# A GCN layer in one stage by slot, and movers found by comparing all pairs

**Trace summary.** How to read it: one execution, slowest core, us unless ns; L and a number is a source line. 1 busy time by engine, 2 the same in 40 slices (tenths; PEclk the granted TensorE clock), 3 DMA queues, 4 the chain that set the end, 5 groups by cost and what they waited for, 6 DMA issues and landing times. The chain is left out here.

```text
span 3226.3 us, 47724 instructions
## 1 busy us (share of the span) xinstructions
PE 2661.2 (82%) x13893; PEld 1437.7 (45%) x13893; DVE 1783.5 (55%) x3993; ACT 1490.4 (46%) x2158; POOL 1351.1 (42%) x2421
## 2 busy tenths in 40 slices
PE   0025669778797999799996988979999999899976
PEld 0025533333343444344453545655555555444444
DVE  7625657656764874489764443425555556423234
ACT  3216746433432442245432774546666666432152
POOL 3664568858632332156543541113333333300136
PEclk9999988989999999999997998999999999999985
DMA  5418956646744784466644322222222233300148
GB/s 166 147 50 256 289 178 213 198 131 154 181 121 128 181 197 116 128 209 218 200 143 149 92 84 79 67 81 99 98 98 98 98 118 131 119 1 22 48 167 349
DMA packets 390005, 451.65 MB, mean 140 GB/s; under 512 B 202419, under 2 KB 228388, under 8 KB 387165
## 3 DMA queue, kind: packets, MB, share of 16 engines
q1 hardware_dynamic: 359870, 369.76, 37.0%
q0 software_dynamic: 29984, 80.02, 8.5%
HBM read 190.68 MB, written 217.75 MB: 127 GB/s over the span
## 5 line engine op out<-in xcount | busy, mean ns | idle before, releaser
L217 PE MATMUL s_ps_z<-s_w,slots 128*128 128x512 f16 x2844 | 647.8, 383 | 64.7 <-DMA s_bias<-in_L_gnn_b 43.1
L217 PEld LDWEIGHTS s_ps_z<-s_w,slots 128*128 128x128 f16 (+1 forms) x2844 | 277.7, 99 | 391.6 <-issue 48.2
L1352 ACT ACTIVATE s_g<-s_g,s_rn 128x512 f32<-128x512 f32 x237 | 170.3, 718 | 304.2 <-POOL s_rn L1231 304.0
L2019 PE MATMUL u_ps_o<-u_w,u_uT 128*128 128x512 f32 x632 | 288.5, 599 | 0.3 <-DVE u_uT L1890 0.3
L1281 DVE SCALAR_TENSOR_TENSOR s_g<-s_ps_z,s_f,s_bias 128x512 f32<-128x512 f32 x237 | 177.4, 748 | 195.2 <-PE s_ps_z L217 186.0
L1231 POOL TENSOR_TENSOR s_rn<-s_em,minus_half 128x1 f32<-128x1 f32 x237 | 171.9, 726 | 212.5 <-DVE s_em L1296 206.5
L2001 PE MATMUL u_ps_z<-slots,u_w 128*128 (+2 forms) x1920 | 236.1, 273 | 0.0
L2127 PE MATMUL z_ps_z<-slots,z_w 128*128 128x512 f16 (+1 forms) x960 | 210.1, 378 | 7.2 <-DMA z_w<-split_root 7.2
L2001 PEld LDWEIGHTS u_ps_z<-slots,u_w 128*128 128x128 f16 x1920 | 173.5, 98 | 37.5 <-issue 0.4
L707 DVE BATCH_NORM_STATS2 u_ny_st<-u_ps_o 128x6 f32<-128x512 f32 x79 | 54.7, 693 | 212.7 <-PE u_ps_o L2019 212.7
L734 ACT ACTIVATE u_h<-u_x,u_n_sh,u_n_rs 128x512 f32<-128x512 f32 x79 | 64.2, 813 | 229.2 <-POOL u_n_sh L729 229.2
(11 more groups left out here) (362 smaller groups left out, 5652.5 us busy)
## 6 DMA issues: line engine op xcount, KB each, us to landing
h_rows<-s_g SPq DMA_DIRECT2D x158, 256.0 KB, 2.3
x_rows<-r_x SPq DMA_DIRECT2D x79, 256.0 KB, 2.9
s_x<-x_rows SPq DMA_DIRECT2D x79, 256.0 KB, 2.9
x_rows<-s_x SPq DMA_DIRECT2D x79, 256.0 KB, 2.0
h_rows<-s_h SPq DMA_DIRECT2D x79, 256.0 KB, 2.4
u_x<-x_rows SPq DMA_DIRECT2D x79, 256.0 KB, 2.9
x_rows<-u_x SPq DMA_DIRECT2D x79, 256.0 KB, 2.1
h_rows<-u_h SPq DMA_DIRECT2D x79, 256.0 KB, 2.3
```

Of the source, the lines that this page charges most:

```text
L217: ins = nc.tensor.matmul(out_ap, a(c), w[:, part * size + c * n:part * size + (c + 1) * n], start=first and c == 0 and m == 0, stop=stop a ...
L1352: nc.scalar.activation(g[b][:, :], g[b][:, :], ACT.Relu, scale=rn[v.buf(2)][:, 0:1]).then_inc(s_h, 1)
L2019: ins = nc.tensor.matmul(ps_o[b][:, :], ut_tile(v, c), w4[:, c * D:(c + 1) * D], start=False, stop=c == C - 1)
```

**Timings so far.**

| what | value |
|---|---|
| time, median of 3 runs | 3239.72 us (3235.13 to 3242.54) |
| the profiled execution: time, span | 3228.05 us, 3226.3 us |
| busy share of the span | PE 82%, DVE 55%, ACT 46%, POOL 42% |
| preparation: edge records / in-degree / movers / movers read / homes scattered by GpSimd | 47 to 77 / 91 to 134 / 150 to 178 / 186 to 211 / 214 to 239 us |
| VectorE and ScalarE in preparation: rank compares | 13 to 41 us, 10 each of 2.82 and 2.38 us |
| `gcn_project`: first norm factor to last product | 253 to 416 us, 79 tiles |
| `gcn_finish`: first transpose to last product with `W_lin` | 426 to 672 us, 59 tiles and then 20 of the zone |
| mean of one in the GCN stages: bn_stats, residual, fp16 low half (VectorE) | 0.69, 0.685, 0.675 us |
| mean of one: norm applied, high half (ScalarE) | 0.81, 0.60 us |
| mean of one in `gcn_finish`: power, other three norm factors (GpSimd) | 0.567, 0.2 us each |

**Reference program.**

```python
x (10000, 512); src, dst (2500,), sorted by dst; edge_attr (2500, 64)
h = relu(layernorm(x))                      # layer 0: GCN
deg = segment_sum(1, dst) + 1               # with a loop at each node
norm = rsqrt(deg)[row] * rsqrt(deg)[col]
hw = h @ W_conv                             # 512 -> 128
agg = segment_sum(hw[row] * norm, col)      # edges and loops
x = x + (agg + b_conv) @ W_lin + b_lin      # 128 -> 512
h = relu(layernorm(x)); x = x + sage(h)     # layer 1: three SAGE layers
h = relu(layernorm(x)); x = x + edge_mlp(h) # layer 2
h = relu(layernorm(x)); x = x + bn_sage(h)  # layer 3
```

**Change tried.** Preparation: the in-degree table in HBM (a scatter of 20 columns, a load) is gone. A zone node is a mover where no edge ends at it; that is counted with passes over all 2500 destinations, 13 of the 20 columns on VectorE and 7 on ScalarE, two passes each. Tile numbers come from one rounding instead of 19 chained compares; the weight maxima move behind the edge bookkeeping, and their reduction over partitions goes through TensorE; the weight split is interleaved with the selection matrices, of which ScalarE now scales two thirds. GCN: one stage works in order of slots, in pairs of tiles, zone first for the projection and last for the finish. x rows are gathered once from the input and stay in SBUF; the projection is an fp32 product, stored as rows of 128 that are already scaled by the source's degree; the norm factors are formed for two tiles at a time; `b_conv @ W_lin` is folded into the bias. The slots of nodes are scattered and those of sources read here, not in the first SAGE layer.

```diff
@@ prepare, gpsimd: taken out
-                for t in range(ET):
-                    nc.gpsimd.indirect_dma_start(
-                        cnt_d[:, :], bass.IndirectOffsetOnAxis(ap=put_u[:, t:t + 1], axis=0),
-                        last_n[:, t:t + 1], None, bounds_check=N - 1, oob_is_err=False).then_inc(s_cntin, 16)
...
-                pool.wait_ge(s_cntin, 16 * ET)
-                nc.gpsimd.dma_start(zone_cnt[:, :], cnt_d[ZONE_NODE:N, :].rearrange("(p a) o -> p (a o)", a=ET))\
-                    .then_inc(s_zone, 16)
@@ prepare, scalar and vector: movers
+                for t in range(ZQ, ET):
+                    for k, col in enumerate((under_id, over_id)):
+                        nc.scalar.activation(junk_s[:, :], row_f, ACT.Sign, bias=col[:, t:t + 1],
+                                             accum_out=above[k][:, t:t + 1]).then_inc(s_above, 1)
+                        act.wait_ge(s_above, 2 * (t - ZQ) + k + 1)
...
+                for t in range(ZQ):
+                    link(nc.vector.tensor_scalar(out=junk_v[:, :], in0=row_f, scalar1=zone_id[:, t:t + 1], scalar2=0.0,
+                                                 op0=ALU.is_equal, op1=ADD, accum_out=in_zone[:, t:t + 1]))
@@ the fused stage (new): gpsimd
+                for g in range(AHEAD):
+                    gather(g)
+                for s in range(STEPS):
+                    if s + AHEAD < PAIRS_ALL:
+                        gather(s + AHEAD)
+                    of_rows(s, 0, factors)
+                    of_end(s, FINISH, factors1)
+                    if 0 <= s - FIRST_SLOT < ET:
+                        zone_slots(s - FIRST_SLOT)
+                        home_slots(s - FIRST_SLOT)
+                    if 0 <= s - FIRST_SOURCE < ET // 3 + 1:
+                        for e in range(3 * (s - FIRST_SOURCE), min(3 * (s - FIRST_SOURCE) + 3, ET)):
+                            source_slot(e)
...
+                    if s >= PAIRS_ALL + 2:
+                        first = 2 * (s - PAIRS_ALL - 2) + (2 if s > PAIRS_ALL + 2 else 0)
+                        for e in range(first, min(2 * (s - PAIRS_ALL - 2) + 4, ET)):
+                            gather_edges(e)
@@ vector
+                for s in range(STEPS):
+                    of_end(s, FINISH, lambda q: carry(q, 0))
+                    of_end(s, FINISH, lambda q: diagonal(q, 0))
+                    of_end(s, FINISH, lambda q: carry(q, 1))
+                    of_end(s, FINISH + 2, lo)
+                    of_rows(s, 0, lambda g: moments(g, 0))
+                    of_rows(s, 2, rows_out)
+                    of_rows(s, 0, lambda g: moments(g, 1))
+                    of_end(s, FINISH, lambda q: diagonal(q, 1))
+                    of_end(s, FINISH, lambda q: residual(q, 0))
+                    of_end(s, FINISH, lambda q: residual(q, 1))
@@ scalar
+                for s in range(STEPS):
+                    of_rows(s, 1, lambda g: normed(g, 0))
+                    of_rows(s, 1, lambda g: normed(g, 1))
+                    of_rows(s, 2, projected)
+                    of_end(s, FINISH, lambda q: convolved(q, 0))
+                    of_rows(s, 1, lambda g: turned(g, 0))
+                    of_rows(s, 1, lambda g: turned(g, 1))
+                    of_end(s, FINISH + 1, lambda q: normed1(q, 0))
+                    of_end(s, FINISH, lambda q: convolved(q, 1))
+                    of_end(s, FINISH + 1, lambda q: normed1(q, 1))
+                    of_end(s, FINISH + 1, hi)
@@ tensor
+                for s in range(STEPS):
+                    of_rows(s, 2, project)
+                    of_end(s, FINISH, lambda q: carry(q, 0))
+                    of_rows(s, 1, lambda g: turn(g, 0))
+                    of_end(s, FINISH, lambda q: convolve(q, 0))
+                    of_rows(s, 1, lambda g: turn(g, 1))
+                    of_end(s, FINISH, lambda q: carry(q, 1))
+                    of_rows(s, 2, rows)
+                    of_end(s, FINISH, lambda q: convolve(q, 1))
+                    of_end(s, FINISH, lambda q: linear(q, 0))
+                    of_end(s, FINISH + 1, lambda q: turn1(q, 0))
+                    of_end(s, FINISH, lambda q: linear(q, 1))
+                    of_end(s, FINISH + 1, lambda q: turn1(q, 1))
```

More of the change, by code:

```diff
@@ L254, in prepare @@
             sel = slots[:, sel_at:sel_at + ET * SELW]
[L255 to L258, removed]
+            jrow_at = sel_at + ET * SELW
+            assert jrow_at + P <= (NT - 1) * D
+            VEC = 2 * D // 16
+            vec = sb(ctx, "w_vec", [VEC, 16])
+            vec_part = [sb(ctx, f"w_vec_part{m}", [VEC, 16], BF16) for m in range(3)]
             col_i = sb(ctx, "g_col_i", [P, EQ], I32)
@@ L278, in prepare @@
             is_last, last_n, first_j = (three[:, k * ET:(k + 1) * ET] for k in range(3))
[L279 to L289, removed]
+            (dcol, weight_mean, weight_gcn, degree, half, vacated, target, before, order, node_f, slot_f) = (
+                sb(ctx, f"g_{n}", [P, ET]) for n in (
+                    "dcol", "weight_mean", "weight_gcn", "degree", "half", "vacated", "target", "before", "order", "node_f", "slot_f"))
+            order_u, mover_u, home_i = (sb(ctx, f"g_{n}", [P, ET], I32) for n in ("order_u", "mover_u", "home_i"))
+            mover_f = sb(ctx, "g_mover_f", [P, ET])
+            in_zone, zone_id, is_mover, mover_before, mover_order, under_id, over_id = (
+                sb(ctx, f"g_{n}", [P, ET]) for n in ("in_zone", "zone_id", "is_mover", "mover_before",
+                                                     "mover_order", "under_id", "over_id"))
+            above = [sb(ctx, f"g_above{k}", [P, ET]) for k in range(2)]
+            mx_col = sb(ctx, "w_mx_col", [NU, 1])
+            mx_diag = sb(ctx, "w_mx_diag", [NU, NU])
+            jrow = slots[:, jrow_at:jrow_at + P]
             tri = sb(ctx, "g_tri", [P, P])
@@ L301, in prepare @@
+            zid, made, s_max, s_maxT, s_diag, s_all, s_exp, s_up, s_hi, s_lo = sems(
+                "w", "zid made max maxT diag all exp up hi lo")
             loaded = [sem(f"w_in{n}") for n in range(NU)]
             stored = pair("w", "out", 4)
[L303 to L309, removed]
+            (s_in, s_blank, s_cast, s_key, s_sign, s_zones, s_above, s_col, s_tri, s_ready, s_init, s_rec, s_recs, s_dcol,
+             s_lineT, s_line, s_ends, s_lines, s_three, s_flag, s_mflag, s_order, s_morder, s_movers, s_ranks,
+             s_mover_out, s_mover_in, s_home, s_node_out, s_degree, s_dis, s_link, s_base, s_selT, s_turn, s_sel, s_selout, s_vec, s_vecpart, s_vecout, s_bn,
+             s_bnT) = sems(
+                "g", "in blank cast key sign zones above col tri ready init rec recs dcol lineT line ends lines three flag "
+                "mflag order morder movers ranks moverout moverin home nodeout degree dis link base selT turn sel selout vec vecpart vecout bn "
+                "bnT")
@@ L424, in _ @@
                         zone_id[:, t:t + 1], None, bounds_check=ZONE - 1, oob_is_err=False).then_inc(s_mover_out, 16)
+                pool.wait_ge(s_degree, 1)
+                nc.gpsimd.tensor_tensor(out=dis_dst[:, :], in0=degree[:, :], in1=half[:, :], op=POW).then_inc(s_dis, 1)
                 pool.wait_ge(s_ranks, 1)
@@ L496, in _ @@
                                              scalar2=0.5 * (E - 1), op0=MUL, op1=ADD))
[L497 to L500, removed]
-                                                        op0=ALU.is_ge, op1=ADD))
@@ L597, in _, with low_half @@
                 dve.wait_ge(s_up, 2)
-                for k, (n, name, c0, m) in enumerate(jobs):
+                dve.wait_ge(s_dis, 1)
+                link(nc.vector.tensor_tensor(out=weight_gcn[:, :], in0=dis_dst[:, :], in1=is_last, op=MUL))
+                def low_half(k):
+                    n, name, c0, m = jobs[k]
                     dve.wait_ge(s_hi, k + 1)
@@ new lines, in gcn_layer, with rows_pair, end_pair, rows_done @@
+    def gcn_layer():
+        ZP = ET // 2
+        FP = (FT + 1) // 2
+        PAIRS_ALL = ZP + FP
+        FINISH = 3
+        assert ET % 2 == 0 and FT % 2 == 1
+        def rows_pair(g):
+            return [FT + 2 * g, FT + 2 * g + 1] if g < ZP else [t for t in (2 * (g - ZP), 2 * (g - ZP) + 1) if t < FT]
+        def end_pair(q):
+            return [t for t in (2 * q, 2 * q + 1) if t < FT] if q < FP else [FT + 2 * (q - FP), FT + 2 * (q - FP) + 1]
+        def rows_done(g, k=1):
+            return min(2 * g + k + 1, NT)
+        def end_done(q, k=1):
+            return min(2 * q + k + 1, FT) if q < FP else 2 * q + k
+        with ExitStack() as ctx:
+            wc = sb(ctx, "q_wc", [P, C * HID])
+            wl = sb(ctx, "q_wl", [HID, D])
+            bias_c = sb(ctx, "q_bias_c", [HID, 1])
+            bias_l = sb(ctx, "q_bias_l", [3, D], BF16)
+            ones3 = sb(ctx, "q_ones3", [3, P], BF16)
+            consts = [sb(ctx, f"q_{n}", [P, 2]) for n in ("minus_one", "eps", "minus_half")]
+            node_l = sb(ctx, "q_node_l", [P, P])
```

(176 more changed lines are left out.)

640 lines of the change are left out of this document (284 added, 356 removed).

**Forecast.** Neither touched stretch was taken as bound by TensorE; preparation waits for GpSimd's chain of one-column transfers. Minus 55 (preparation), 30 (GCN) and 2 (first SAGE layer): 3240 - 87 = 3153 us, range 3105 to 3200.

**Effect.** Run time went down by 3.0%.

The kernel after takes 3143.66 us, the median of four runs (3137.41 to 3147.58), against 3241.13 us before (3235.13 to 3244.09): 0.970 of it, 95% interval 0.9678 to 0.9721, or 97.5 us less.

A forecast was written before the change was run, and what follows sets the result against it.

The forecast's parts named there:

- preparation minus 55: Preparation: in-degree scatters leave GpSimd's chain, first mover scatter near 85 us instead of 150, 10 us given back; minus 55 us.
- GCN minus 30: Fused GCN stage: 28 full steps, 12 project-only, 13 finish-only and 25 us besides, 410 us against 440; minus 30 us.
- first SAGE layer minus 2: First SAGE layer: it loses its slot scatters, but TensorE sets its pace; minus 2 us.
- The 10 us to be given back: Preparation: the weight split now runs beside the remaining GpSimd transfers, which slow as the in-degree scatters did; 10 us lost.
- the 9 us assumed: Fused GCN stage: time taken for each of 28 full steps, against 10 us before.
- the 12 us of overlap: Fused GCN stage: the steps, start, edge gap and end give 422 us, taken as 410 for some overlap.
- The strongest way to the other side: Fused GCN stage: four nearly equal engines wait in fixed order, 13 us a full step, 112 us more, 3265 us; slower 0.05.
- the 7 us forecast for its work at full clock: Fused GCN stage: TensorE's work for a pair of tiles, about 7 us at full clock.
- the 8.2 us forecast for GpSimd: Fused GCN stage, a pair of tiles: two gathers, two sets of factors, two slot scatters for 20 steps; about 8.2 us.

**Why the time fell, point by point.**

The kernel became 97.5 us faster because work left GpSimd at two places where GpSimd's own program set the pace. Preparation ended 54 us earlier: with the in-degree scatters and their load put back into GpSimd's chain there, and the compares that replace them taken out, the kernel was 36.7 us slower, and all of it lay in preparation (37.3 us). The other 17 us of the 54 were not taken apart. The first SAGE layer became 31.6 us shorter: with its slot scatters and source reads alone done a second time there, the kernel was 32.9 us slower and that layer 36.8 us longer. Those scatters filled GpSimd's time, so that TensorE was busy for 68.2 of 79.0 us there; without them it was busy for 59.0 of 59.0. The fused GCN stage gave 16.3 us, although it took over the slot scatters: with these left out it was 20.0 us shorter still (one execution).

The prediction was 3153 us, from three terms: preparation minus 55, GCN minus 30, first SAGE layer minus 2. The measured 3143.66 us lies in its range, 9 us from the forecast, but that is in part luck: two of the three terms were wrong, one by 14 us too much and one by 30 us too little, and the smaller error hid about half of the larger.

- Preparation, minus 55 us by taking in-degree scatters out of GpSimd's chain: the mechanism and the sum were right, minus 54. The first mover scatter was forecast near 85 us and came at 83.0, instead of 150. But the forecast gave the whole gain to these scatters, and put back alone they cost 37 us; the rest of the new preparation gave 17. The 10 us to be given back, since the weight split would now slow other transfers, were 16.7 (27.4 and 27.7 us for the reads of movers and the scatters of homes, which had taken 18.9 and 19.5).
- "The first SAGE layer loses its slot scatters, but TensorE sets its pace: minus 2 us": this step failed. In the tiles in which GpSimd issued slot scatters, a power of 0.95 us and two scatters filled all of GpSimd's time at 3.96 us a tile, and the power was needed for each tile; without them a tile took 2.6 to 2.9 us, and only then did TensorE set the pace. TensorE's busy share of that layer (307.1 of 355.4 us) hid it, since most of the layer's time lies in other tiles. The second SAGE layer, nearly the same work without scatters (TensorE busy for 302.0 us), took 324.0 us before: that comparison stood in the trace, and gave the 31 us.
- GCN, minus 30 us: mis-sized, it was minus 16.3. The forecast counted 28 steps in which a pair of tiles is projected and another finished (full steps), 12 that only project and 13 that only finish. The full steps were better than the 9 us assumed, 8.0 on the mean of 28 (27 us to the good). The steps that only project took 5.45 us and more instead of 5, held by VectorE's order of two instructions (with that order changed alone the stage was 16.5 us shorter, in one execution). The steps that only finish took 8.07 us and more instead of 6.5, up to 10.5 where TensorE's granted clock was lower (0.66 to 0.78). TensorE's projections began at 214.6 us, the full steps at 276.4, and the last projection at 501.1 of a stage from 196.3 to 615.1: start, project-only and finish-only steps together took 194 us where 169.5 stood in the sum, and the 12 us of overlap that the sum then took off did not exist; the stages before had taken 435.5 us, not 440.
- The strongest way to the other side, 13 us a full step since four nearly equal engines wait for each other, did not come: with the slot scatters left out the step was 6.60 us, TensorE busy throughout, near the 7 us forecast for its work at full clock. With them it was 7.9 us, between the 8.2 us forecast for GpSimd and the 7.5 that the costs named there add up to (four transfers of 1.28 us, two sets of factors of 1.2).
- The 10 us to be given back rest on GpSimd's transfers beside VectorE's weight split. The Trainium skill's page "SBUF — State Buffer", section "Who interferes with whom", says that a VectorE instruction with two SBUF inputs contends with a GpSimd instruction that reads SBUF, and one with a single input, outside the two-port modes, does not. The trace agrees: a one-column scatter took 0.98 us beside the weight maxima (one input), and 2.6 to 3.0 us where it was issued early in a low half (two inputs, 2.35 us long).

**What to carry to other kernels.**

Price a small transfer by the stage that issues it, not by its bytes: in this kernel 40 one-column scatters and 20 reads cost 32 to 37 us where GpSimd made a factor for every tile, the 40 scatters 20 us in a stage with a little room, and 20 scatters with their load 37 us in a chain that nothing else filled. A stage's share of TensorE is a mean: where an identical stage without the extra work is in the trace, subtract the two before saying that the work hides. In programs with a fixed order, look for the loop that a result makes through all the engines back to the instruction ahead of it; two lines exchanged on VectorE were worth 16 us.

**What the runs showed of the hardware.**

- One indirect transfer of GpSimd costs 0.98 us and 0.30 us until the next, for 4 bytes a row (movers, counts) as for 2048 bytes a row (the gathers of x, mean 978 ns). Some took longer: the record scatters, 16 bytes a row, 1.19 us, and the home scatters in the first SAGE layer 1.33 us on the mean.
- Beside a low half of the weight split on VectorE (2.35 us) such a transfer took up to 3.0 us: each of the eleven longer ones in preparation ended 0.82 to 0.88 us after the low half did. One that was issued 0.05 us after a low half began took 0.95 us.
- Norm factors for two tiles at once cost GpSimd hardly more than for one: the power took 0.71 us on 128x2 where it took 0.567 on 128x1, the other three 0.2 us in either shape. In the first SAGE layer, beside other work on VectorE, the power on 128x1 took 0.74 us before and 0.84 after.
- The last stretch of the same program took 120.5 us in one execution and 136.0 in another, with DMA rates of 395 to 417 GB/s and of 202 to 417 in its main part; five profiles of kernels with the change had 134 to 137 us. What made the one execution faster is open.
